# Last expert mixture of a vision block: all eight experts for every token in place of sorted blocks

**Profiler page.** How to read it: one execution, slowest core, us unless ns; L and a number is a source line. 1 busy time by engine, 2 the same in 40 slices (tenths; PEclk the granted TensorE clock), 3 DMA queues, 4 the chain that set the end, 5 groups by cost and what they waited for, 6 DMA issues and landing times. The chain is left out here.

```text
span 5963.0 us, 122269 instructions
## 1 busy us (share of the span) xinstructions
PE 4718.7 (79%) x45760; PEld 4025.3 (68%) x45770; DVE 3284.2 (55%) x8799; ACT 2704.6 (45%) x6650; POOL 2584.8 (43%) x2967
## 2 busy tenths in 40 slices
PE   5666659999999999999999998787433369585596
PEld 3333359999999999999999988332331269333595
DVE  2554457766666666666666623666897435114121
ACT  2333335555555555555555522433323246214585
POOL 1443458656666666666566600001231264301744
PEclk7555579999999999999999979998767689798798
DMA  1111134333333333333323200000000434112232
GB/s 42 61 50 43 61 126 138 118 114 102 114 100 113 112 103 111 105 114 102 114 100 114 74 1 2 4 0 2 0 0 1 125 103 115 34 41 64 89 99 75
DMA packets 290128, 445.35 MB, mean 75 GB/s; under 512 B 41348, under 2 KB 186886, under 8 KB 281350
## 3 DMA queue, kind: packets, MB, share of 16 engines
q1 hardware_dynamic: 273158, 403.95, 21.1%
q0 software_dynamic: 16384, 33.59, 1.9%
HBM read 340.06 MB, written 97.39 MB: 73 GB/s over the span
## 5 line engine op out<-in xcount | busy, mean ns | idle before, releaser
L896 PE MATMUL bank<-dg_table,dg_one_hot 128*128 128x144 bf16 x27648 | 1904.4, 227 | 13.1 <-ACT dg_one_hot L1005 10.8
L896 PEld LDWEIGHTS bank<-dg_table,dg_one_hot 128*128 128x128 bf16 x27648 | 1828.7, 101 | 31.8 <-issue 13.6
L1077 DVE TENSOR_TENSOR dg_products<-bank,dg_weight 128x432 f32<-128x432 f32 x1536 | 916.2, 600 | 54.2 <-POOL dg_folded L843 33.3
L834 POOL TENSOR_TENSOR dg_products<-dg_products 128x576 f32<-128x576 f32 x512 | 720.3, 1407 | 383.0 <-DVE dg_products L1077 201.0
L837 POOL TENSOR_TENSOR dg_products<-dg_products 128x288 f32<-128x288 f32 x512 | 407.4, 796 | 504.4 <-DVE dg_one_hot L1063 504.0
L1047 DVE TENSOR_TENSOR bank<-bank,dg_gate_c 128x8 f32<-128x8 f32 x1024 | 177.7, 174 | 806.8 <-ACT bank L969 799.4
L1000 ACT ACTIVATE dg_cell_distance<-dg_index,dg_minus_cell 128x1152 bf16<-128x1152 bf16 x384 | 478.4, 1246 | 20.8 <-DMA dg_index<-cell_index 20.7
L971 ACT ACTIVATE dg_tanh_cell<-bank 128x8 f32<-128x8 f32 x1024 | 182.0, 178 | 651.8 <-DVE bank L1050 651.8
L1005 ACT ACTIVATE dg_one_hot<-dg_cell_distance 128x1152 bf16<-128x1152 bf16 x384 | 444.7, 1158 | 50.7 <-PE bank L896 49.8
L876 PE MATMUL bank<-dg_hidden,dg_v_w 128*128 128x8 f32 x2048 | 358.1, 247 | 75.9 <-DVE dg_hidden L1055 66.1
L876 PEld LDWEIGHTS bank<-dg_hidden,dg_v_w 128*128 128x128 f32 x2048 | 320.7, 194 | 127.9 <-DVE dg_hidden L1055 121.6
(11 more groups left out here) (424 smaller groups left out, 8539.7 us busy)
## 6 DMA issues: line engine op xcount, KB each, us to landing
dg_index<-cell_index SPq DMA_DIRECT2D x512, 288.0 KB, 3.3
dg_table<-window_table SPq DMA_DIRECT2D x64, 1728.0 KB, 8.9
tap_weight<-df_weight SPq DMA_DIRECT2D x16, 1296.0 KB, 4.8
dg_weight<-tap_weight SPq DMA_DIRECT2D x64, 324.0 KB, 9.4
window_table<-df_windows SPq DMA_DIRECT2D x16, 864.0 KB, 3.5
ex_slot_inputs<-ex_slots_in SPq DMA_DIRECT2D x40, 256.0 KB, 3.7
ex_slots_in<-ex_slot_inputs SPq DMA_DIRECT2D x40, 256.0 KB
ex_slot_outputs<-ex_slots_out SPq DMA_DIRECT2D x40, 256.0 KB
```

Source lines behind the costliest of these rows:

```text
L834: pool.tensor_tensor(by[:, 0:4, :], by[:, 0:4, :], by[:, 4:8, :], ALU.add).then_inc(s_add, 1)
L896: mm = pe.matmul(bank(tri)[:, at * UNIT:(at + 1) * UNIT], hot[n % HELD][c][:, tap * TILE:(tap + 1) * TILE], table[k][:, c, g, e, :], start ...
L1077: dve.tensor_tensor(prod[n % 2][:, m * PER_BANK:(m + 1) * PER_BANK, :].rearrange("p t (w c) -> p (t w) c", c=GC), bank(TRI * q + tri)[:, 0 ...
```

**Starting point.**

| | before |
|---|---|
| time, median of 3 runs | 5949.79 us (5944.78 to 5965.48) |
| profiled execution: time, span | 5965.12 us, 5963.0 us |
| PE busy (TensorE matmul) | 4718.7 us, 79% |
| DVE busy (VectorE) | 3284.2 us, 55% |
| ACT busy (ScalarE) | 2704.6 us, 45% |
| POOL busy (GpSimd) | 2584.8 us, 43% |
| HBM read, written | 340.06 MB, 97.39 MB |

**Computes.**

```python
logits = xt @ Wr + br
probs = jax.nn.softmax(logits, axis=-1)
top_p, top_idx = jax.lax.top_k(probs, 2)
weights = top_p / top_p.sum(axis=-1, keepdims=True)
xn = (xt - mu) * jax.lax.rsqrt(var + 1e-5)
xe = xn[None] * ln_g[:, None, :] + ln_b[:, None, :]
h = jax.nn.gelu(jnp.einsum('end,edh->enh', xe, W1) + b1[:, None, :], approximate=False)
y = jnp.einsum('enh,ehd->end', h, W2) + b2[:, None, :]
sel = jnp.take_along_axis(jnp.transpose(y, (1, 0, 2)), top_idx[:, :, None], axis=1)
out = (weights[:, :, None] * sel).sum(axis=1)
...
x = x + out
```

**Patch.** The sorting and everything through HBM is gone. The normalised channels of all tokens stay in SBUF (`u`). A slot is one group of 512 tokens and one expert; there are 16 x 8 slots. For each, `first` multiplies by W1 in four products of 512 columns, ScalarE applies Gelu, and `second` multiplies back to token rows in sixteen products of 128 columns. VectorE multiplies each output by the token's share of that expert (zero for an expert not chosen) and adds it up over the eight experts. `residual` turns the input and adds the shares times b2, once per group. The scaling of W1 and the shift of b1 by the normalisation's gain move into the loop over images. Cut diff (declarations, the parameter loads and most of the choice of experts, whose steps are those of before without the sort, are left out):

```diff
-                ex.blocks_sync(sp)
-                ex.out.sync(sp)
+                sp.wait_ge(s_const, START + 1)
+                for n in range(PER):
+                    sp.dma_start(b2[n * E:(n + 1) * E, n, :], args["L3_ffn_b2"]).then_inc(s_b2, 16)
+                for g in range(GROUPS):
+                    sp.wait_ge(s_out, START + g + 1)
+                    sp.dma_start(out_rows[g], rows[g % 2][:, :, :]).then_inc(s_stored[g % 2], 16)
+                for k in range(2):
+                    sp.wait_ge(s_stored[k], START + 16 * (GROUPS // 2))
...
-                ex.constants(pool)
-                ex.scatter_gpsimd(pool)
-                ex.combine_gpsimd(pool)
+                pool.memset(b2[:, :, :], 0.0).then_inc(s_const, 1)
+                for e in range(E):
+                    pool.memset(order[:, e:e + 1], float(E - e)).then_inc(s_const, 1)
...
+                def shift(b):
+                    if b == IMG // 2:
+                        pe.wait_ge(s_w, START + 16 * NPAR)
+                        for e in range(E):
+                            for c in range(K):
+                                at = e * K + c
+                                mm = pe.matmul(core.bank[5][:, at:at + 1], w1[:, e * HID + c * C:e * HID + (c + 1) * C], gain[:, 1, e:e + 1], start=True, stop=True)
+                        mm.then_inc(s_shift, 1)
+
+                ahead(pe, IMG, route, lambda b: norm.tensor(pe, 2 * b, x_halves(core, b)), shift)
...
+                def first(n, c):
+                    g, e = divmod(n, E)
+                    if n:
+                        pe.wait_ge(s_hid, START + K * (n - 1) + c + 1)
+                    pe.matmul(pre[c][:, :], w1[:, e * HID + c * C:e * HID + (c + 1) * C], u[:, g * HALF:(g + 1) * HALF], start=True, stop=True).then_inc(s_pre, 1)
+
+                def second(n, j):
+                    e = n % E
+                    if j == 0:
+                        if n >= 2:
+                            pe.wait_ge(s_acc, START + J * (n - 1))
+                        pe.wait_ge(s_hid, START + K * (n + 1))
                     for c in range(K):
-                        at = e * K + c
-                        mm = pe.matmul(core.bank[5][:, at:at + 1], w1[:, e * HID + c * C:e * HID + (c + 1) * C], gain[:, 1, e:e + 1], start=True, stop=True)
-                mm.then_inc(s_shift, 1)
-                ex.choose_tensor(pe)
-
-                def first(r):
-
+                        mm = pe.matmul(outs[n % 2][:, j * C:(j + 1) * C], hid[n % 3][:, c, j * TILE:(j + 1) * TILE], w2[:, e * HID + c * C:e * HID + (c + 1) * C],
+                                       start=(c == 0), stop=(c == K - 1))
+                    if j == J - 1:
+                        mm.then_inc(s_y, 1)
+
+                def residual(g):
+                    if g >= 2:
+                        pe.wait_ge(s_out, START + g - 1)
+                    for j in range(J):
+                        t = g * J + j
+                        pe.matmul(sums[g % 2][:, j * C:(j + 1) * C], X[:, t * TILE:(t + 1) * TILE], core.ident[:, :], start=True, stop=False)
+                        mm = pe.matmul(sums[g % 2][:, j * C:(j + 1) * C], share_t[:, t // PER, :], b2[:, t % PER, :], start=False, stop=True)
+                    mm.then_inc(s_x, 1)
+
+                for h in range(2):
+                    pe.wait_ge(norm.s_out, START + norm.ready(2 * IMG - 1, h))
+                pe.wait_ge(s_scaled, START + E)
+                for n in range(SLOTS + 2):
+                    if n == 5:
+                        pe.wait_ge(s_share, START + 1)
+                        for k in range(T // PER):
+                            mm = pe.transpose(sums[1][:, k * TILE:(k + 1) * TILE], share[:, k * TILE:(k + 1) * TILE], core.ident[:, :])
+                        mm.then_inc(s_turn, 1)
+                    if n % E == 0 and n:
+                        if n == E:
+                            pe.wait_ge(s_share_t, START + 1)
+                            pe.wait_ge(s_b2, START + 16 * PER)
+                        residual(n // E - 1)
                     for c in range(K):
-                        mm = pe.matmul(pre[r][:, c * TILE:(c + 1) * TILE], ex.w1[r][:, c * C:(c + 1) * C], ex.xt[r][:, :], start=True, stop=True)
-                    return mm
-
-                def second(r, expert):
-
-                    for c in range(K):
-                        mm = pe.matmul(outs[r][:, 0:C], hid[r][:, c * TILE:(c + 1) * TILE], w2[:, bass.ds(expert * HID + c * C, C)],
-                                       start=(c == 0), stop=(c == K - 1))
-                    return mm
-
-                ex.blocks_tensor(pe, first, second)
-                ex.combine_tensor(pe)
+                        if n < SLOTS:
+                            first(n, c)
+                        if n >= 2:
+                            second(n - 2, c)
...
+                def scale(b):
+                    if b >= IMG // 2:
+                        act.wait_ge(s_shift, START + 1)
+                        for e in range(2 * b - E, 2 * b - E + 2):
+                            of = slice(e * HID, (e + 1) * HID)
+                            act.activation(w1[:, of], w1[:, of], ACT.Copy, scale=gain[:, 0, e:e + 1]).then_inc(s_scaled, 1)
+
+                ahead(act, IMG, lambda b: norm.scalar(act, 2 * b + 1, 1e-5), lambda b: norm.scalar(act, 2 * b, 1e-5), scale)
+                act.wait_ge(s_step, START + 2)
+                act.activation(share[:, :], share[:, :], ACT.Exp).then_inc(s_exp, 1)
                 act.preload_act_table(ACT.Gelu)
+                act.wait_ge(s_shift, START + 2)
+                for n in range(SLOTS):
+                    e = n % E
                     for c in range(K):
+                        act.wait_ge(s_pre, START + K * n + c + 1)
+                        if n >= 3 and c == 0:
+                            act.wait_ge(s_y, START + n - 2)
+                        act.activation(hid[n % 3][:, c, :], pre[c][:, :], ACT.Gelu, bias=b1[:, e * K + c:e * K + c + 1]).then_inc(s_hid, 1)
...
+                for n in range(SLOTS):
+                    g, e = divmod(n, E)
+                    a = acc[g % 2]
+                    dve.wait_ge(s_y, START + n + 1)
+                    if e == 0 and g >= 2:
+                        dve.wait_ge(s_out, START + g - 1)
+                    for j in range(J):
+                        t, at = g * J + j, slice(j * C, (j + 1) * C)
+                        own = share[:, t * E + e:t * E + e + 1]
+                        if e == 0:
+                            dve.tensor_scalar(a[:, at], outs[n % 2][:, at], own, None, ALU.mult).then_inc(s_acc, 1)
+                        else:
+                            dve.wait_ge(s_acc, START + J * (n - 1) + j + 1)
+                            dve.scalar_tensor_tensor(out=a[:, at], in0=outs[n % 2][:, at], scalar=own, in1=a[:, at], op0=ALU.mult, op1=ALU.add).then_inc(s_acc, 1)
+                    if n == 3:
+                        dve.wait_ge(s_turn, START + 1)
+                        dve.tensor_copy(share_t[:, :, :].rearrange("p k t -> p (k t)"), sums[1][:, :]).then_inc(s_share_t, 1)
+                    if e == E - 1:
+                        dve.wait_ge(s_acc, START + J * (n + 1))
+                        dve.wait_ge(s_x, START + g + 1)
+                        dve.wait_ge(s_stored[g % 2], START + 16 * (g // 2))
+                        dve.tensor_tensor(rows[g % 2][:, :, :].rearrange("p j c -> p (j c)"), a[:, :], sums[g % 2][:, :], ALU.add).then_inc(s_out, 1)
```

More of the change, by code:

```diff
@@ L2454, in normed_experts_ffn @@
     K = HID // C
+    T, J = TOK // TILE, HALF // TILE
+    GROUPS, PER = T // J, TILE // E
+    SLOTS = GROUPS * E
+    out_rows = core.out.rearrange("i r w c -> (i r w) c").rearrange("(g j p) c -> g p j c", j=J, p=TILE)
     with ExitStack() as mem:
[L2456 to L2459, removed]
+        sb = lambda n, shape: core.sb(mem, f"nx_{n}", shape)
+        gate_w, gate_b = sb("gate_w", [C, E]), sb("gate_b", [TILE, E])
+        v, u = sb("v", [C, PIX]), sb("u", [C, TOK])
+        w1, w2 = sb("w1", [C, E * HID]), sb("w2", [C, E * HID])
@@ L2460, in normed_experts_ffn @@
         by_w2 = w2[:, :].rearrange("p (e k d) -> p e k d", e=E, k=K)
[L2461 to L2467, removed]
+        b1, gain = sb("b1", [C, E * K]), sb("gain", [C, 2, E])
@@ new lines, in normed_experts_ffn @@
+        b2 = sb("b2_of_tile", [TILE, PER, C])
+        share, rest, top, pair = sb("share", [TILE, T * E]), sb("probs_rest", [TILE, T * E]), sb("top", [TILE, T]), sb("pair_sum", [TILE, T])
+        hot = [sb(f"hot{k}", [TILE, T * E]) for k in range(2)]
+        order = sb("order", [TILE, E])
+        share_t = sb("share_t", [TILE, GROUPS * J // PER, TILE])
+        hid = [sb(f"hidden{k}", [C, K, HALF]) for k in range(3)]
+        acc = [sb(f"acc{k}", [TILE, HALF]) for k in range(2)]
+        rows = [sb(f"out_rows{k}", [TILE, J, C]) for k in range(2)]
@@ new lines, in normed_experts_ffn @@
```

(125 more changed lines are left out.)

**Effect.** Slower: a run takes 7.3% more time than it did.

| | before | after |
|---|---|---|
| time, median of 8 runs each | 5950.96 us (5944.78 to 5965.48) | 6385.47 us (6381.5 to 6388.66) |
| ratio | | 1.0726 (95% interval 1.0714 to 1.0738) |
| profiled execution: time, span | 5965.12 us, 5963.0 us | 6395.62 us, 6393.8 us |

The change makes the kernel 434.5 us (7.3%) slower. The profile page of the kernel after says where the work went: engines' busy time, the traffic with HBM, and the chain that ended last.

The account below looks back on a forecast made before the run. The prediction took TensorE to bound the slots: 10 (bias shift) + 4 (first wait) + 932 (slots, residual and bias) + 5 (tail) - 502 (removed) = +449 us on 5949.8 us, written as about 6397 us, range 6360 to 6430.

Parts of the forecast that it names:

- TensorE would bound a slot of 512 tokens and one expert, at 7.06 us: Expert slots: 8 wide records of 0.434 us and 32 narrow of 0.112 us; 128 slots take 903 us.
- the old blocks were bound by TensorE too: Old expert stage: TensorE busy all 270 of 270 us at the 2.4 GHz level, ScalarE and VectorE with room.
- the products would be about 3.6 times as many: Expert stage: 144 sorted blocks do two chosen experts' work; all eight take about 3.6 times the products.
- the rest of the layer would not pay for them: From the normalising loop's end to the kernel's end: sorting, scatter, blocks, gather, combination removed, about 502 us.
- moving the bias shift into the normalising loop would show 10 us: Normalising loop: takes in 13.66 us of bias-shift products, some 4 us hidden and 10 us showing.
- the first slots would wait 4 us for the softmax and the Gelu table: Start of the slots: about 4 us of waiting, with the choice itself running beside the first four slots.
- the tail take 5 us: End of the kernel: a tail of about 5 us in the sum.
- the 449 us of the sum: Whole kernel: 10 + 4 + 932 + 5 - 502 = +449 us on the median of 5949.8 us.
- products at half their record time: Expert stage: dense products at half their measured record time, stage 466 us, time about 5930 us; faster had chance 0.01.

**Why the prediction was right.**

The main cause of the 434.5 us: the products of the experts run at TensorE's pace in both kernels, and computing all eight experts for every token takes TensorE 925 us, while everything that the change removed (sorting, scatter, the old blocks, gather, combination) took 502 us together. The forecast was 6397 us (6360 to 6430); measured were 6385.5 us. The mechanism was right, and every added term was somewhat too high.

- **That TensorE would bound a slot of 512 tokens and one expert, at 7.06 us**, worked out from the pace of records of the same two shapes in the kernel before. It is 7.01 us. Two runs show that TensorE sets it: with every Gelu and every weighted sum done twice the kernel took 6386.0 us, and the stage of the slots 933.9 us in place of 932.4; with half of the second products left out it took 6152.9 us, and the stage 703.7 us, which is 228.7 us less where the records left out are worth 128 x 1.78 = 228 us. A third shows that no large fixed cost hides in the sum: with four experts in place of eight the kernel took 5928.7 us, 7.03 us for each slot less, when each is set against the kernel before that ran beside it.
- **That the old blocks were bound by TensorE too**, read from its busy share of 100%. The reading was right, but that share doesn't show it: with bfloat16 operands for the experts TensorE was also shown busy all along while ScalarE set the pace. What shows it is the pace, 0.112 us per narrow record in the old blocks and 0.111 us in the new kernel, where twice the work of the other engines changed nothing.
- **That the products would be about 3.6 times as many and the rest of the layer would not pay for them.** The old stage had 144 blocks of 128 tokens, the new one has 512 of that size. What the change removed was read as 502 us from the end of the normalising loop to the end of the kernel, and all of it went (118 us bias shift, choice and scatter, 273 us blocks, 111 us gather and combination), as the new stage holds little but TensorE's products, 927.8 of 932.4 us. The run with four experts comes out 15.6 us under the kernel before, though it still does 1.8 times its products.
- **That moving the bias shift into the normalising loop would show 10 us**, 13.66 us less 4 that hide. It shows 7.3 us: the image with the shift takes 21.0 us and its neighbour 13.7 us. The price was that of a low clock: the old shift, behind the loop, ran at a granted clock of 0.50 (the 1.2 GHz level). Inside the loop the same 64 records took 8.74 us, 1.00 for the first 5 us and 0.50 at the end. Some 2.8 us of it hide in a wait, and the products behind it, still at 0.50, lose 1.6 us.
- **That the first slots would wait 4 us for the softmax and the Gelu table, and the tail take 5 us.** TensorE's first product of a slot to its last took 927.8 us, 1.9 us more than sixteen groups and the turning of the shares (925.9 us). Those 1.9 us are not the wait that was forecast but nearly all a low clock: from 5463 to 5466 us it was 0.55, and the wide records began 0.85 us apart, twice the usual 0.43. Before its first product TensorE waited 1.4 us for the last scaled weights, and this lies inside the loop, which grew by 7.7 us. The tail is 4.6 us. The choice of experts took VectorE until 5476 us, while TensorE was still at the first slots, as forecast.
- **What the sum made too high.** Its terms give 5949.8 + 449 = 6398.8 us, where 6397 was written. In the profiled executions the layer begins 7.0 us earlier, 4.9 us of it variation of the layers ahead that the change doesn't touch. Without those 7.0 us the spans differ by 437.8 us, against the 449 us of the sum; the 11 us are the slots (6), the loop (2), the start (2) and rounding. The slots were too dear because 36 wide records were read with the modelled end of the last, 15.62 us, where the next product starts after 15.45, and because the narrow pace was taken over a stretch in which some records are missing.
- **The way to the other side that was named, products at half their record time,** pointed at the right quantity. With bfloat16 operands for the experts the kernel took 5768.5 us, 3.0% less than the float32 kernel before (two runs). TensorE's share falls so far that ScalarE becomes the limit at 2.4 us per slot. So the loss of computing all eight experts hangs on the price of a float32 product. That dense wins in bfloat16 is not shown outright, as no run gives the sorted kernel bfloat16 products too. Its blocks keep ScalarE busy 240 of 273 us, so as long as ScalarE's work stays, it could gain some 33 us there (an estimate), less than the 175.8 us that the dense one is ahead.

**What to carry to other kernels.**

Before sorted rows are replaced by a dense computation, price the dense side by the pace of records of the same shape and type in a stretch where TensorE is full, and the sorted side by the wall time between the stages around it, not by engines' busy time. Here a slot costs 7.0 us in float32 and the sorting with its blocks was worth 502 us. Dense with four experts was 0.2% ahead of the sorted kernel, about even, and with eight it lost by 7.3%. When the operands may be bfloat16, look first for the engine that becomes the limit then, and read that from who waits for whom: TensorE's busy share was 100% in both cases here.

**What the runs showed of the hardware.**

- A float32 product leaves two records and each lasts twice as long as one of bfloat16. A product of 512 columns takes 0.86 us in float32 and four of 128 columns 0.89 us. With bfloat16 operands for the experts there are moments at a granted clock of 1.00 in which ScalarE doesn't hold TensorE up (four narrow products and a wide one in 0.44 us, near 5454 us): the wide one takes 0.21 us and four narrow ones 0.23 us. That is a factor of 4, for wide and narrow products alike:

```profile
5453.60 0.38 PE L2541 MATMUL bank<-nx_u,nx_w_bf 128*128 128x512 bf16 x1
5453.81 0.39 PE L2550 MATMUL bank<-nx_w_bf,nx_hidden 128*128 128x128 bf16 x4
5454.04 0.38 PE L2541 MATMUL bank<-nx_u,nx_w_bf 128*128 128x512 bf16 x1
```

- The weight load of a 128 x 128 block has a mean of 192 ns per record in float32 and 98 ns in bfloat16. The Trainium skill, on its page "TensorE: Matmul & The Clock Gate" (section "Weight-path perf modes — Fast Weight Load (FWL) and DoubleRow"), states that the faster weight load works for 128 weights that aren't FP32 and was measured at about twice the speed; these two means agree with that. No run here changes the loads alone. In float32 they add almost nothing to the pace, since narrow products, with four times the loads, take 0.87 ns per column and record and wide ones 0.84 ns.
- Gelus of 512 columns to bfloat16 that follow one another without a wait go at 0.58 us each (254.18 us busy for 437), though their mean length is 0.80 us: neighbours overlap. A Gelu to float32 that waits for each product has a mean length of 0.69 us.
- The same 64 records of products of one column took 13.66 us behind the old loop, at a granted clock of 0.50 (the 1.2 GHz level), and 8.74 us inside the new loop, where the clock was 1.00 for the first 5 us and 0.50 at the end. Before the fall TensorE had been busy 3.95 of 5 us in the old loop's last stretch, and all the time with these single-column products inside the new loop:

```profile
5455.00:5460.00 5.00, 3.95 (x24) 2.93 (x25) 1.81 (x6) 2.86 (x5) 0.00 (x0) 1.00 0.00 0
5460.50:5474.20 13.70, 13.69 (x66) 13.66 (x66) 12.08 (x21) 2.67 (x4) 0.00 (x0) 0.50 0.00 1
...
5415.90:5418.00 2.10, 2.10 (x21) 2.07 (x19) 0.63 (x2) 1.84 (x4) 0.00 (x0) 1.00 0.00 0
5422.00:5424.00 2.00, 2.00 (x11) 2.00 (x11) 0.00 (x0) 0.00 (x0) 0.00 (x0) 0.50 0.00 0
```

The first two rows are the kernel before, the last two the kernel after; the columns are stretch, length, busy us (records) of PE, PEld, DVE, ACT and POOL, granted clock, DMA share and GB/s.
